# Projections of batches 1 to 3 in quarters, and transfers reordered, in a fused attention and expert-layer kernel

## What was changed

The projections of batches 1 to 3 (two of query and key, one of values, for each) were made in halves of 512 tokens, 18 pieces over cycles 5 to 33, beside the `warm` product of the cycle. Now they are made in quarters of 256 tokens, 36 pieces, one in each of cycles 5 to 40, and those cycles have no `warm` product. The transfers of the experts' weights start and end at cycles given by two lists (the last expert is loaded at cycle 31, not 36, and its parts stored at 34, not 40); a group's queries and keys are loaded two cycles later, and in a cycle that has both, the rows of maxima are sent ahead of the group's load and of the projections' stores.

```diff
--- before.py
+++ after.py
@@ -58,19 +58,27 @@
 TURN_AT = -3
 
 
+QUARTERS = 4
+QUARTER = N // QUARTERS
+SPREAD = 3 * QUARTERS
+
+
 def qk_cycle(b, i):
-    return TURN_AT + 2 * B + 10 * (b - 1) + 5 * i // 3
+
+    return 5 + SPREAD * (b - 1) + i
 
 
 EXTRA = defaultdict(list)
 for b in range(1, B):
     for f in range(2):
         EXTRA[TURN_AT + 2 * (b - 1) + f].append(("turn", b, f))
-    for i in range(6):
-        EXTRA[qk_cycle(b, i)].append(("qk", b, i // 2, i % 2) if i < 4 else ("v", b, i - 4))
+    for i in range(SPREAD):
+        r, f = i // QUARTERS, i % QUARTERS
+        EXTRA[qk_cycle(b, i)].append(("qk", b, r, f) if r < 2 else ("v", b, f))
 
 for c in range(FIRST_UP):
-    EXTRA[c].append(("warm",))
+    if all(piece[0] not in ("qk", "v") for piece in EXTRA[c]):
+        EXTRA[c].append(("warm",))
 for w in range(UNITS):
     EXTRA[w * PER - 3].append(("mturn", w))
 KA = dict(b1=3, kmean=4, kturn=7, kax=9, kphi=9, kpsi=11, kphi2=11, kpsit=18, kout=20)
@@ -310,8 +318,9 @@
         AHEAD = 16
 
 
-        def split_cycle(e):
-            return 1 + 5 * e
+
+        SPLIT_AT = (0, 6, 10, 15, 18, 23, 26, 31)
+        PARTS_AT = (6, 10, 14, 18, 22, 26, 30, 34)
 
         block = ctx.enter_context(nc.Block())
 
@@ -391,14 +400,16 @@
                 sp.dma_start(dst, src).then_inc(sig("loaded"), 16)
 
             for c in range(-LEAD, LAST):
-                if (c + LEAD + 8) % PER == 0:
-                    w = (c + LEAD + 8) // PER
+                if c % PER == PER - 2 and 0 <= (c + 2) // PER < UNITS:
+                    max_rows((c + 2) // PER)
+                if (c + LEAD + 6) % PER == 0:
+                    w = (c + LEAD + 6) // PER
                     if 3 <= w < UNITS:
                         load_group(w)
                 for b in range(1, B):
                     for r in range(2):
-                        if c == qk_cycle(b, 2 * r + 1) + 2:
-                            sp.wait_ge(sig("qk_split"), 4 * (b - 1) + 2 * r + 2)
+                        if c == qk_cycle(b, QUARTERS * r + QUARTERS - 1) + 2:
+                            sp.wait_ge(sig("qk_split"), 2 * QUARTERS * (b - 1) + QUARTERS * (r + 1))
                             store_qk(b, r)
                 if c == KA["kmean"] + 1:
                     sp.wait_ge(sig("b_drained"), B_AT["kmean",] + 1)
@@ -412,18 +423,16 @@
                     sp.wait_ge(sig("fac_stored"), 16)
                     for b in range(B):
                         sp.dma_start(vfac[:, b:b + 1], fac_dram[b * H:(b + 1) * H, :].rearrange("h (d o) -> (h d) o", o=1)).then_inc(sig("fac_loaded"), 16)
-                if c % PER == PER - 2 and 0 <= (c + 2) // PER < UNITS:
-                    max_rows((c + 2) // PER)
                 if c == -2:
                     for dst, src in loads[AHEAD:]:
                         sp.dma_start(dst, src).then_inc(sig("loaded"), 16)
                 for e in range(E):
-                    if c == split_cycle(e):
+                    if c == SPLIT_AT[e]:
                         if e >= 2:
                             sp.wait_ge(sig("w_split"), e - 1)
                         sp.dma_start(w_raw[:, e % 2, 0:DM], a["L0_ffn_W1"][e]).then_inc(sig(f"raw_loaded{e % 2}"), 16)
                         sp.dma_start(w_raw[:, e % 2, DM:].rearrange("p (c d) -> p c d", d=C), a["L0_ffn_W2"][e].rearrange("(c p) d -> p c d", p=P)).then_inc(sig(f"raw_loaded{e % 2}"), 16)
-                    if c == split_cycle(e) + 4:
+                    if c == PARTS_AT[e]:
                         sp.wait_ge(sig("w_split"), e + 1)
                         for i, src in enumerate((w_hi, w_lo)):
                             sp.dma_start(w_dram[e, i], src[:, e % 2, :].bitcast(F32)).then_inc(sig(f"w_stored{e % 2}"), 16)
@@ -433,7 +442,7 @@
                     sp.dma_start(o_dram[w].rearrange("j r n -> (j r) n"), oT[:, w % 2, :]).then_inc(sig(f"o_stored{w % 2}"), 16)
                 for h in range(HALVES):
                     r = c - half_start(h)
-                    if r == -12:
+                    if r == -10:
                         if h:
                             sp.wait_ge(sig("a_drained"), A_AT["p_proj", h - 1] + 1)
                         sp.dma_start(xg[:, :, :], a["L0_attn_x"][h // 2][HALF * (h % 2):HALF * (h % 2 + 1)].rearrange("(t p) c -> p t c", p=P)).then_inc(sig("xg_loaded"), 16)
@@ -557,11 +566,11 @@
                 fill_b(key)
                 if piece[0] == "qk":
                     r, f = piece[2:]
-                    m = mm(b_bank(key), wqkv[:, C * r:C * (r + 1)], hT[:, b, HALF * f:HALF * (f + 1)], start=True, stop=True)
+                    m = mm(b_bank(key)[:, 0:QUARTER], wqkv[:, C * r:C * (r + 1)], hT[:, b, QUARTER * f:QUARTER * (f + 1)], start=True, stop=True)
                 else:
                     f = piece[2]
-                    for t in range(HT):
-                        m = mm(b_bank(key)[:, P * t:P * (t + 1)], hT[:, b, HALF * f + P * t:HALF * f + P * (t + 1)], wqkv[:, 2 * C:3 * C], start=True, stop=True)
+                    for t in range(QUARTER // P):
+                        m = mm(b_bank(key)[:, P * t:P * (t + 1)], hT[:, b, QUARTER * f + P * t:QUARTER * f + P * (t + 1)], wqkv[:, 2 * C:3 * C], start=True, stop=True)
                 m.then_inc(sig("b_filled"), 1)
 
             def ka(piece):
@@ -794,12 +803,13 @@
                               accum_out=hsum[:, b * 2 + f:b * 2 + f + 1])
                     elif piece[0] == "qk":
                         b, r, f = piece[1:]
-                        need(act, "qk_split", 4 * (b - 2) + 2 * r + f + 1)
-                        drain(piece, qk_raw[:, r, HALF * f:HALF * (f + 1)], ACT.Identity, scale=qk_scale[:, r:r + 1])
+                        need(act, "qk_split", 2 * QUARTERS * (b - 2) + QUARTERS * r + f + 1)
+                        drain(piece, qk_raw[:, r, QUARTER * f:QUARTER * (f + 1)], ACT.Identity, cols=slice(0, QUARTER), scale=qk_scale[:, r:r + 1])
                     elif piece[0] == "v":
                         b, f = piece[1:]
-                        drain(piece, v_heads[:, b, 4 * f:4 * f + 4, :, 0:HD], ACT.Copy,
-                              src=lambda at: at.rearrange("p (t h d) -> p t h d", h=H, d=HD))
+                        tq = QUARTER // P
+                        drain(piece, v_heads[:, b, tq * f:tq * (f + 1), :, 0:HD], ACT.Copy,
+                              src=lambda at: at[:, 0:QUARTER].rearrange("p (t h d) -> p t h d", h=H, d=HD))
                     elif piece[0] == "up":
                         f = piece[1]
                         e = f // CH % E
@@ -1131,7 +1141,7 @@
                 tt(accT[:, h % 2, :], accT[:, h % 2, :], weighted[:, n % 2, :], ALU.add).then_inc(sig("moe_added"), 1)
 
             def split_qk(b, r, f):
-                cols = slice(HALF * f, HALF * (f + 1))
+                cols = slice(QUARTER * f, QUARTER * (f + 1))
                 pool.wait_ge(sig("b_drained"), B_AT["qk", b, r, f] + 1)
                 pool.wait_ge(sig(f"qk_stored{r}"), 48 * b)
                 ch.link(copy(qk_hi[:, r, cols], qk_raw[:, r, cols]))
@@ -1201,7 +1211,7 @@
                     if piece[0] == "qk":
                         split_qk(*piece[1:])
                 for e in range(E):
-                    if c == split_cycle(e) + 2:
+                    if c == SPLIT_AT[e] + 2:
                         split_expert(e)
                 if c == KA["kpsi"] + 3:
                     pool.wait_ge(sig("ka_var"), 1)
```

## The program it belongs to

```python
h = _layernorm(x) * (1 + ca) + sa
qkv = (x @ Wqkv).reshape(Bx, Nx, 3, H, HD).transpose(2, 0, 3, 1, 4)
attn = jnp.einsum('bhnd,bhmd->bhnm', q, k) * (SCALE / TEMPERATURE)
attn = attn * alpha[None, :, None, None] + beta[None, :, None, None]
attn = jax.nn.softmax(attn, axis=-1) * gamma[None, :, None, None]
...
enhanced_v = v * (1.0 + ka)
out = jnp.einsum('bhnm,bhmd->bhnd', attn, enhanced_v)
...
route[...] = topv                       # two of eight experts
mid = jax.nn.relu(jnp.einsum('nd,edh->neh', t, W1) + b1)
eout = jnp.einsum('neh,ehd->ned', mid, W2) + b2
moe_out = jnp.einsum('ne,ned->nd', route, eout)
out = moe_out.reshape(B, S, -1) @ W_out + b_out
```

## The kernel as it stood

| | |
|---|---|
| median of 3 runs | 1132.0 us (1130.62 to 1132.15) |
| profiled execution | 1129.36 us, span 1127.5 us |
| mean granted TensorE clock | 0.97 |
| TensorE (PE) busy | 1047.8 us, 93% |
| VectorE (DVE) busy | 836.1 us, 74% |
| ScalarE (ACT) busy | 805.8 us, 71% |
| GpSimd (POOL) busy | 650.5 us, 58% |
| DMA | 147.93 MB, mean 131 GB/s |

### Its profile

How to read it: one execution, slowest core, us unless ns; L and a number is a source line. 1 busy time by engine, 2 the same in 40 slices (tenths; PEclk the granted TensorE clock), 3 DMA queues, 4 the chain that set the end, 5 groups by cost and what they waited for, 6 DMA issues and landing times.

```text
span 1127.5 us, 19400 instructions
## 1 busy us (share of the span) xinstructions
PE 1047.8 (93%) x6342; PEld 511.5 (45%) x6342; DVE 836.1 (74%) x1564; ACT 805.8 (71%) x1485; POOL 650.5 (58%) x817
## 2 busy tenths in 40 slices
PE   4588889989999999999999999999999999999797
PEld 3133333434454445444544445444544454445575
DVE  6877688877788778877788778877787778812654
ACT  2068777678777787777777777777777777776675
POOL 3814475336666666656566666666665666664322
PEclk9579899999999999999999999999999999999899
DMA  4516566534332444444443434244434443243464
GB/s 124 160 44 208 190 209 209 164 95 135 122 114 84 135 125 136 124 127 125 123 118 108 145 112 120 90 139 125 136 109 131 125 127 103 95 122 124 133 205 131
DMA packets 91258, 147.93 MB, mean 131 GB/s; under 512 B 14372, under 2 KB 32600, under 8 KB 91160
## 3 DMA queue, kind: packets, MB, share of 16 engines
q1 hardware_dynamic: 91160, 146.70, 43.0%
HBM read 114.54 MB, written 31.59 MB: 130 GB/s over the span
## 4 chain that ended last, share of the span: by engine, by line
PE 79%; DVE 9%; ACT 5%; DMA 3%; issue 2%; SPq 1%; POOL 1%; POOLq 0%; DVEq 0%; ACTq 0%
PE ps L521 18%; PE ps L506 18%; PE ps L485 13%; PE ps L487 10%; PE ps L486 10%; DVE mxp L839 5%; ACT probs L718 3%; PE ps L511 1%; PE ps L611 1%; DVE weighted L991 1%; PE ps L560 1%; PE ps L651 1%; PE ps L707 1%; DMA o_dram<-oT 1%; PE ps L646 1%
## 5 line engine op out<-in xcount | busy, mean ns | idle before, releaser
L839 DVE TENSOR_REDUCE mxp<-ps 128x1 f32<-128x512 f32 x1024 | 655.7, 684 | 170.5 <-PE ps L506 158.8
L718 ACT ACTIVATE probs<-ps 128x512 f32<-128x512 f32 x1024 | 556.2, 595 | 233.1 <-PE ps L511 232.3
L506 PE MATMUL ps<-K,Q 24*128 24x512 f32 x1024 | 265.1, 512 | 56.7 <-DVE mxp L839 30.0
L1123 POOL TENSOR_TENSOR mid_lo<-mid,mid_hi 128x512 fp32r<-128x512 f32 x209 | 267.1, 1278 | 16.7
L521 PE MATMUL ps<-probs,V 128*32 128x512 f32 x2048 | 275.3, 609 | 0.2 <-ACT probs L718 0.2
L506 PEld LDWEIGHTS ps<-K,Q 24*128 24x128 f32 x1024 | 100.3, 187 | 364.3 <-DVE mxp L839 310.9
L511 PE MATMUL ps<-Q,K 32*128 32x512 f32 x1024 | 259.1, 499 | 0.0
L1122 POOL CAST mid_hi<-mid 128x512 fp32r<-128x512 f32 x209 | 127.7, 611 | 210.1 <-ACT mid L718 210.1
L718 ACT ACTIVATE mid<-ps,b1T 128x512 f32<-128x512 f32 x256 | 176.7, 690 | 0.1
L485 PE MATMUL ps<-t_hi,w_hi 128*128 128x512 f32 x256 | 124.7, 487 | 0.0
L1131 POOL TENSOR_TENSOR accT<-accT,weighted 128x512 f32<-128x512 f32 x64 | 86.6, 1353 | 62.1 <-DVE weighted L991 62.1
(11 more groups left out here) (185 smaller groups left out, 864.4 us busy)
## 6 DMA issues: line engine op xcount, KB each, us to landing
w_hi<-w_dram SPq DMA_DIRECT2D x128, 256.0 KB, 3.0
w_lo<-w_dram SPq DMA_DIRECT2D x128, 256.0 KB, 4.0
route_bc<-route_dram SPq DMA_DIRECT2D x64, 256.0 KB, 4.4
K<-k_dram SPq DMA_DIRECT2D x128, 96.0 KB
o_dram<-oT SPq DMA_DIRECT2D x32, 256.0 KB, 2.0
Q<-q_dram SPq DMA_DIRECT2D x128, 48.0 KB
w_raw<-in_L_ffn_W SPq DMA_DIRECT2D x16, 256.0 KB, 4.4
w_dram<-w_hi SPq DMA_DIRECT2D x8, 512.0 KB, 2.7
```

What stands on the lines that cost most here:

```text
L506: mm(a_bank(("max", c, k, i)), Q[wm % BUFS][s, P * nt:P * (nt + 1)], K[wm % BUFS][s, HALF * mh:HALF * (mh + 1)], start=True, stop=True).th ...
L718: return act_fn(dst, b_bank(key)[part, cols] if src is None else src(b_bank(key)), func, **kw).then_inc(sig("b_drained"), 1)
L839: red(mxp[:, wm % 2, i // 2, i % 2, 2 * k + j:2 * k + j + 1], a_bank(("max", c, k, j)), X, ALU.max).then_inc(sig("a_drained"), 1)
L1123: tt(mid_lo[:, s, :], mid[:, f % 2, :], mid_hi[:, s, :].bitcast(F32), ALU.subtract).then_inc(sig("mid_split"), 1)
```

## Expected

Where the change acts, TensorE was taken to hold cycles with a half, and ScalarE's draining of the three banks to hold cycles with a quarter. The sum +2.5 - 3 - 1.5 = -2 gave 1130 us, range 1121 to 1138.

## Measured

The edit cost 0.77% of the run time.

| | before | after |
|---|---|---|
| median | 1131.49 us (1129.76 to 1132.15, 6 runs) | 1140.88 us (1136.33 to 1147.43, 6 runs) |
| ratio | | 1.0077, 95% interval 1.0049 to 1.0105 |
| profiled execution, span | 1129.36 us, 1127.5 us | 1136.33 us, 1134.5 us |
| mean granted TensorE clock | 0.970 | 0.958 |
| PE busy | 1047.8 us | 1045.6 us |

A forecast was written before the change was run, and what follows sets the result against it.

The forecast's parts named there:

- +2.5 us for the quarters: Cycles 5 to 40: quarters lose 3 to 5 us on paper, counted as 2.5 since some cycles wait for other things anyway.
- -4.5 us for the transfers: Moved transfers: -3 us for the wait for a row of maxima, -1.5 us for the chain through GpSimd's root.
- The prediction's strongest case for the other side: Quarters cost the full 5 us and more, transfer waits return elsewhere in SyncE's order: 1136 us; slower had chance 0.29.
- The cycle's length: Cycles with a quarter: quad 0 begins 1.79 us after quad 1, so a cycle takes about 3.2 us.
- After cycle 47 TensorE's work is unchanged, and what is won before stays won: Behind cycle 47: same TensorE work, so the earlier gain is kept to the end.
- -3 for the rows of maxima: The wait for a row of maxima, 3.49 us in the chain, should go, as the row is sent first: -3 us.
- -1.5 for GpSimd's root behind the last expert's split: Chain through GpSimd's root at 209.55 us: the last expert's split comes five cycles earlier, an estimated -1.5 us.

## Looking back

### Why the prediction was wrong

**Main cause.** The change made the kernel slower, 1140.88 against 1131.49 us, above all because a projection quarter takes a slot in the ring of three PSUM banks that ScalarE drains. The first group of score products of the next cycle (quad 0) then can't be written before ScalarE has drained both exponentials of this cycle's second group (quad 1). A cycle is the pipeline's step, here from one product with the values to the next. Most cycles with a quarter take 3.23 us, where a cycle without a piece took 2.77 us and one with a half 3.35 us, and now 36 cycles have a piece and not 18. With the quarters in a fourth bank that was free, and all else as changed, the kernel went from a ratio of 1.0077 to 1.0015 to the time before; with the transfers left where they were, the same edit took it from 1.0051 to 0.9989. Both times it is 0.62%, some 7 us where a ratio of 1.0077 means 8.7 us, and the cycles fell to 2.73 to 2.76 us. That is what the slot costs the kernel after; that the whole loss against the kernel before comes from it isn't shown, since the other bank also made cycles shorter than they were before (2.73 us against a mean of 3.06), while the granted clock stayed lower (below). Another 0.26% of ratio, between the whole change (1.0077) and the quarters alone (1.0051), goes with the moved transfers, within intervals that overlap.

**The step that failed.** The prediction's sum was +2.5 us for the quarters and -4.5 us for the transfers, -2 us in all; a ratio of 1.0077 is +8.7 us. The quarters alone cost 5.8 us, 3.3 us more than the term for them, and the transfers moved beside them cost 2.9 us where 4.5 us were to be won, 7.4 us off. The intervals of the two ratios put that 2.9 between about -0.8 and +6.7 us, so a gain of 4.5 us lies outside them. The larger miss is thus the credit for the transfers. The prediction's strongest case for the other side, quarters at 5 us and more and waits that come back elsewhere in SyncE's order, had both mechanisms, at 1136 us and so too cheap.

**The cycle's length: right.** The prediction took 1.79 us from quad 1 to the next quad 0 from one cycle of the kernel before, in which a short matmul that turns a group's maxima was the extra fill, and forecast about 3.2 us for each cycle with a quarter. It is 1.80 us and 3.23 us. With 3.23 us its own working, 36 cycles that had a mean of 3.06 us, gives 6.1 us and not 3 to 5.

**The cost of the quarters: too small.** The prediction charged 2.5 us, out of 3 to 5 us on paper, since some of these cycles wait for other things anyway. The quarters alone, with the transfers untouched, cost a ratio of 1.0051 (1.0034 to 1.0069), 5.8 us, and a bank of their own gave back 7 us. In the profiled execution cycles 14 to 45 did grow by only 2.0 us with the quarters alone (111.2 against 109.2 us). What was missing from the sum lies mostly elsewhere: 1.2 us in cycles 1 to 14 and 2.7 us in cycles 49 to 255, against 1.0 us less in cycles 45 to 49. That execution took 1134.64 us, the fastest of twelve; where the median, 1139.15 us, spends the rest no trace shows.

**"After cycle 47 TensorE's work is unchanged, and what is won before stays won": false in one part.** The work is the same, its time is not. Cycles 49 to 255 took 784.3 us in the trace before and 788.4 us in the trace after, by stretches of half clock at about 359, 482 and 850 us. Both kernels leave TensorE idle for the same 1.78 us in the same place; timeline and windows of the kernel before:

```profile
352.20 0.50 PE L506 MATMUL ps<-K,Q 24*128 24x512 f32 x1 [1.78 <-DVE mxp L839]
```

```profile
350.00:355.00 5.00, 3.22 (x22) 1.59 (x22) 4.41 (x12) 2.48 (x7) 3.64 (x5) 1.00 0.36 111
355.00:360.00 5.00, 5.00 (x36) 2.15 (x29) 4.90 (x13) 3.87 (x8) 3.33 (x4) 1.00 0.30 100
```

and of the kernel after:

```profile
357.50 0.50 PE L515 MATMUL ps<-K,Q 24*128 24x512 f32 x1 [1.78 <-DVE mxp L849]
```

```profile
355.00:360.00 5.00, 3.22 (x22) 1.42 (x14) 4.42 (x11) 2.58 (x7) 3.67 (x5) 0.91 0.56 161
360.00:365.00 5.00, 5.00 (x30) 1.88 (x34) 3.33 (x10) 2.75 (x5) 1.92 (x3) 0.75 0.59 173
```

The busy time up to the end of the idle gap is the same 3.22 us, and the granted clock, the third number from the end of a window (1.00 and 1.00 against 0.91 and 0.75), is not: after the gap one execution went on at 2.4 GHz and the other at 1.2 GHz for a while. Three such stretches cost the 4.1 us, about 1.4 us each. The Trainium skill, "TensorE: Matmul & The Clock Gate", "Part 1: The HAM clock gate", says that the monitor's window runs freely and doesn't start with the kernel. The two traces agree with that in that identical work with an identical gap came out either way. The runs don't prove that the moment of the gap decides it, and how much of the medians' difference comes from such stretches stays open; the traces are one execution each.

**The unread products and the clock: not shown to be the main cause, and not cleared.** The change also takes 36 matmuls out whose result nobody reads. The kernel after had half clock in stretches, at 103 to 113 us and at 151 to 157 us, where the one before had none. Putting the unread products back beside the quarters brought the clock up in both (to 0.89 and 1.00 in windows of 15 and 10 us, from 0.66 and 0.66) and left the time at 1.0063 against 1.0077; the two intervals leave room for a gain of up to about 0.5%. In the profiled execution with them back, four cycles in these stretches got 3.1 us shorter together, and two others, in a stretch of half clock that lasted longer, 2.1 us longer; most other cycles with a quarter kept their 3.23 us, which the ring holds at full clock too.

Over all runs the median of the mean granted clocks was 0.965 for the kernel before, 0.9555 for the kernel after, 0.9565 with the quarters alone and 0.9605 with the unread products back. The quarters' own bank didn't raise it (0.9545 with the transfers moved, 0.9555 without), so the 0.62% that it gave back doesn't come from more clock. But the kernels without unread products all stand about 0.01 below the one before, and in the runs of one kernel 0.01 less clock goes with some 5 to 10 us more time. How much of the loss against the kernel before is clock, and whether the own bank's shorter cycles only made up for it, stays open: the kernel with the quarters in their own bank and the unread products kept wasn't run.

**The gain of the transfers: wrong side.** The prediction counted -4.5 us: -3 for the rows of maxima and -1.5 for GpSimd's root behind the last expert's split. Both waits went, as foreseen, but they were worth less: with the transfers moved alone the cycle that waited for its row took 3.61 us where it had taken 5.61, 2.0 us and not 3, and the cycle behind the root 2.99 us where it had taken 3.14. Beside the quarters there was no wait for a row left to remove: with the transfers where they had been, that cycle took 3.58 us. And the moved transfers alone made the kernel slower, 1.0097 (1.0077 to 1.0118). What was wrong in this step is that it priced only the waits that the move removes, by what the chain of waits of the kernel before shows of them. The two expert lists bring others: expert 5 now follows the wait for the small factors in SyncE's order, GpSimd stands 5.00 us for it and makes the parts of the maxima after it, and TensorE waits 3.12 us in cycle 30; the partial outputs of cycle 32 are issued 5.75 us after that cycle's product with the values and not 1.80 us after it, behind other transfers, and cycle 37 takes 8.05 us where it had taken 4.97. With halves and unread products, those two lists put back and the rest of the move kept, the ratio was 0.9990 (0.9971 to 1.0009). Beside the quarters the lists cost far less (0.26% in ratio where alone they cost about 1%), and cycle 30 took 3.59 us and cycle 37 4.22 us: the two parts of the change don't add. Slower quarter cycles give late transfers time to arrive, and with the quarters in their own bank, at 2.73 us a cycle, the stalls were back with the moved transfers (5.62 and 10.18 us in cycles 30 and 37) and absent without them (3.23 and 4.36 us). That explains the cycles and not the medians: there too the moved transfers cost 0.26% (1.0015 against 0.9989). Why they cost about 1% beside the halves stays open.

### What to carry to other kernels

Before an engine's work is cut into smaller pieces, count the fills of the shared ring of banks in a cycle: each piece takes a slot however short it is, and a cycle held by waiting for drains doesn't shrink when the engine has less to do. Look for a bank that is free in that stretch; here it was worth 0.6%, and less work for TensorE without it brought no gain. When transfers move in a queue that issues in order, price what they now stand behind and what an in-order engine does after waiting for them, and not only the wait that disappears. Take the gain of a removed wait from the cycle that it holds and not from its length in the chain, and look whether the other half of the change removes it already.

### What the runs showed of the hardware

One thing was not expected: a kernel with the same instructions from cycle 47 on took 784.3 or 788.4 us for cycles 49 to 255, by whether the granted clock fell to half after equal idle gaps of 1.78 us. In the traces of the six other kernels it took 785.8 to 788.7 us. In the six runs of the kernel after, the times of 1136.33 to 1147.43 us went with mean granted clocks of 0.958 down to 0.948. A difference of 0.3% in such a kernel needs several runs of each side and not one profile.
